# Row tiles read back in another order, MLP temporaries moved, embedding projected by head, negation ahead of the sigmoid

## The edit

There are three parts. First, the ring: the addresses of places 1 and 2 are swapped (place 1 now lies where the score vectors f2b were, place 2 where the blocks eb were), the first loads are issued in another order with other waits, and the MLP's temporaries move out of place 3's first half into the upper half of the embedding's own tile. Second, GpSimd negates a maximum ahead of the sigmoid that it took before it. Third, the projection is done by head: each 128 x 128 x 128 product with a block-diagonal weight becomes two products of a 64-row half with a 64 x 64 weight, and the four PSUM banks hold half of the rows of one head each.

```diff
-                for b, where in enumerate(((96, 112), (64, 80), (32, 48), (128, 144)))]
+                for b, where in enumerate(((96, 112), (32, 48), (64, 80), (128, 144)))]
...
-        et = at("et", [P, 8, CH], 128)
+        et = [emb[:, TPC * k:TPC * (k + 1), P:2 * P] for k in range(4)]
...
             for h in range(H):
+                sp.wait_ge(att_out[h], 16 * (T - 2))
+            sp.wait_ge(tanh_ready, H * T)
+            for c in range(KC):
+                load_ring(1, 0, c)
+            sp.wait_ge(hmax_ready, H * T)
+            load_ring(3, 2, 0)
+            sp.wait_ge(eT_filled, 2 * H * T)
+            for c in range(KC):
+                load_ring(2, 1, c)
+            sp.wait_ge(hb_ready, KC * NCH)
+            load_ring(3, 2, 1)
+            for h in range(H):
                 sp.wait_ge(att_out[h], 16 * (T - 1))
-            for c in range(KC):
-                sp.wait_ge(eT_filled, 2 * H * T)
-                load_ring(1, 0, c)
-            for c in range(KC):
-                sp.wait_ge(tanh_ready, H * T)
-                load_ring(2, 1, c)
-            for c in range(KC):
-                sp.wait_ge(hb_ready, KC * NCH)
-                load_ring(3, 2, c)
...
             def tile_d(i, m, last=False):
                 for h in range(H):
+                    negate_max(i, m, h)
                     if h < 2:
                         sigmoid(i, m, h + 2, True)
                     elif not last:
                         sigmoid(i + 1, m + 1, h - 2, True)
-                    negate_max(i, m, h)
...
+            negate_max(0, 0, 0)
+            sigmoid(0, 0, 1, False)
+            sigmoid(0, 0, 2, False)
+            negate_max(0, 0, 1)
+            sigmoid(0, 0, 3, True)
+            for h in range(2, H):
                 negate_max(0, 0, h)
-                if h + 1 < H:
-                    sigmoid(0, 0, h + 1, False)
-            sigmoid(1, 1, 0, False)
-            sigmoid(1, 1, 1, False)
-            negate_max(1, 1, 0)
-            sigmoid(1, 1, 2, True)
-            for h in range(1, H):
-                sigmoid(*((1, 1, 3) if h == 1 else (2, 2, h - 2)), True)
-                negate_max(1, 1, h)
-            for i in range(2, T - 1):
+                sigmoid(1, 1, h - 2, True)
+            for i in range(1, T - 1):
                 tile_d(i, i)
...
-                for g in range(NCH):
-                    if f == 0:
-                        pe.wait_ge(z_relu, NCH)
-                    else:
-                        pe.wait_ge(emb_ready, g + 1)
-                    for t in range(TPC):
-                        j = TPC * g + t
-                        last = pe.matmul(bank[g][:, t * P:(t + 1) * P], hb[:, f, j * P:(j + 1) * P], w_scaled[:, f])
-                    last.then_inc(emb_filled, 1)
+                if f == 0:
+                    pe.wait_ge(z_relu, NCH)
+                for g in range(2):
+                    if f > 0:
+                        pe.wait_ge(emb_ready, 2 * (g + 1))
+                    for t in range(T // 2):
+                        j = T // 2 * g + t
+
+                        for m in range(2):
+                            r = slice(m * E, (m + 1) * E)
+                            last = pe.matmul(bank[2 * g + m][:, t * E:(t + 1) * E], hb[r, f, j * P:(j + 1) * P],
+                                             w_scaled[r, f, r])
+                            if t == T // 2 - 1:
+                                last.then_inc(emb_filled, 1)
```

More of the change, by code:

```diff
@@ L352, in z_bank, with z_sums @@
             return n if n < NCH else 4 + n % 2
+        def z_sums(n):
+            return bank[z_bank(n)].rearrange("p (t n) -> p t n", t=TPC)
         def y_count(n, c):
@@ L541, in tile_d @@
                         sigmoid(i + 1, m + 1, h - 2, True)
-                    negate_max(i, m, h)
             sigmoid_part(LATE, tanh_ready, sig_ready)
-            for h in range(H):
-                negate_max(0, 0, h)
-                if h + 1 < H:
-                    sigmoid(0, 0, h + 1, False)
-            sigmoid(1, 1, 0, False)
-            sigmoid(1, 1, 1, False)
-            negate_max(1, 1, 0)
-            sigmoid(1, 1, 2, True)
-            for h in range(1, H):
-                sigmoid(*((1, 1, 3) if h == 1 else (2, 2, h - 2)), True)
-                negate_max(1, 1, h)
-            for i in range(2, T - 1):
+            negate_max(0, 0, 0)
[4 more added lines that the diff above has]
+            for h in range(2, H):
+                negate_max(0, 0, h)
+                sigmoid(1, 1, h - 2, True)
+            for i in range(1, T - 1):
                 tile_d(i, i)
@@ L778, in z_in @@
                 wait(act, hb_ready, n - 1)
-                act.activation(et[:, n % 2], bank[z_bank(n)], ACT.Exp, bias=vec[:, EMLP_B, f:f + 1]
+                act.activation(et[n % 2], z_sums(n), ACT.Exp, bias=vec[:, EMLP_B, f:f + 1]
                                ).then_inc(z_exp, 1)
-                act.activation(et[:, 2 + n % 2], bank[z_bank(n)], ACT.Relu, bias=vec[:, EMLP_B, f:f + 1]
+                act.activation(et[2 + n % 2], z_sums(n), ACT.Relu, bias=vec[:, EMLP_B, f:f + 1]
                                ).then_inc(z_relu, 1)
@@ L1176, in attend_emb @@
                 for j in range(T):
-                    if isinstance(n, int) and n == 0 and j % TPC == 0:
-                        pe.wait_ge(emb_ready, NCH * c + j // TPC + 1)
+                    if isinstance(n, int) and n == 0 and j % (T // 2) == 0:
+                        pe.wait_ge(emb_ready, NCH * c + 2 * (j // (T // 2)) + 2)
                     for m in range(2):
@@ L1612, in hidden @@
                         dve.wait_ge(xn1_act, c - XN1_DVE + 1)
-                dve.scalar_tensor_tensor(et[:, 4 + n % 2], et[:, n % 2], 1.0, xc[:, f, cs], ALU.min, ALU.add
-                                         ).then_inc(z_t, 1)
+                dve.scalar_tensor_tensor(et[n % 2], et[n % 2], 1.0, xc[:, f, cs].rearrange("p (t n) -> p t n", t=TPC),
+                                         ALU.min, ALU.add).then_inc(z_t, 1)
                 if n == NCH + 1:
@@ L1622, in hidden @@
                 dve.wait_ge(z_t, n + 1)
-                dve.scalar_tensor_tensor(hb[:, f, cs], et[:, 2 + n % 2], -1.0, et[:, 4 + n % 2], ALU.add,
-                                         ALU.add).then_inc(hb_ready, 1)
+                dve.scalar_tensor_tensor(hb[:, f, cs].rearrange("p (t n) -> p t n", t=TPC), et[2 + n % 2], -1.0,
+                                         et[n % 2], ALU.add, ALU.add).then_inc(hb_ready, 1)
             def add_emb_bias(f):
@@ L1629, in add_emb_bias @@
                 dve.wait_ge(emb_bias_ready, f + 1)
[L1630 to L1634, removed]
+                for n in range(NCH):
+                    g, h = n // 2, 2 * f + n % 2
+                    es = slice(E * (n % 2), E * (n % 2 + 1))
+                    dve.wait_ge(emb_filled, NCH * f + 2 * (g + 1))
+                    dve.tensor_tensor(emb[:, T // 2 * g:T // 2 * (g + 1), h * E:(h + 1) * E],
+                                      bank[n].rearrange("p (t n) -> p t n", t=T // 2),
+                                      emb_bias[:, f, es].unsqueeze(1).broadcast_to([P, T // 2, E]), ALU.add
                                       ).then_inc(emb_ready, 1)
```

## The computation

```python
h = relu(layernorm(x))
x = x + softmax(q @ k.T / 16 + 2 * adj) @ v         # layer 0, on h
X = relu(layernorm(x))                              # layer 1
Xw = X by head @ W                                  # 4 heads of 64
sig = sigmoid(f1[:, :, None] + f2[:, None, :])      # f1, f2: per head and node
att = masked_softmax(adj * sig, adj != 0)           # 4 x 2048 x 2048
Xn = batchnorm(att @ Xw)
emb = batchnorm(elu(Xn @ Wm.T + bm) + Xn)
Y = elu((att @ emb by head) @ W)
out = x + batchnorm(elu(Y @ Wd.T + bd) + Y)
```

## The kernel as it stood

| | us |
|---|---|
| median of three runs | 741.16 |
| the profiled execution's own time | 741.17 |
| its span | 739.4 |
| PE busy in the span | 685.2 (93%) |
| DVE busy | 562.9 (76%) |
| ACT busy | 440.5 (60%) |
| POOL busy | 233.6 (32%) |

### Its profile

How to read it: one execution, slowest core, us unless ns; L and a number is a source line. 1 busy time by engine, 2 the same in 40 slices (tenths; PEclk the granted TensorE clock), 3 DMA queues, 4 the chain that set the end, 5 groups by cost and what they waited for, 6 DMA issues and landing times.

```text
span 739.4 us, 17847 instructions
## 1 busy us (share of the span) xinstructions
PE 685.2 (93%) x7096; PEld 609.4 (82%) x7096; DVE 562.9 (76%) x949; ACT 440.5 (60%) x570; POOL 233.6 (32%) x184
## 2 busy tenths in 40 slices
PE   8999999999999967899998999999999999999895
PEld 7878888888888866788887888888885899999885
DVE  4768888888888769999999999999986734333325
ACT  4733334344334589899999999999975212121112
POOL 1600010000000044857787768584910000000000
PEclk9999999999999996999999999999999999999999
DMA  7105453443533324787777777777728499999973
GB/s 225 61 13 215 156 187 113 172 169 113 195 145 135 122 113 168 293 323 296 319 299 301 311 307 293 286 303 310 299 117 359 184 423 426 425 426 428 428 312 114
DMA packets 30664, 182.75 MB, mean 247 GB/s; under 512 B 3600, under 2 KB 9104, under 8 KB 9104
## 3 DMA queue, kind: packets, MB, share of 16 engines
q1 hardware_dynamic: 30608, 181.95, 62.4%
HBM read 100.15 MB, written 81.79 MB: 246 GB/s over the span
## 4 chain that ended last, share of the span: by engine, by line
PE 45%; issue 24%; ACT 24%; DVE 5%; POOL 1%; DMA 1%; POOLq 0%; DVEq 0%; ACTq 0%
PE banks L964 12%; PE banks L937 11%; ACT eb L707 9%; PE banks L1059 7%; ACT eb L702 5%; PE banks L1072 4%; ACT eb_more L707 4%; PE banks L946 4%; ACT eb_more L702 3%; ACT att L715 2%; PE banks L1131 1%; PE banks L923 1%; PE banks L978 1%; DVE eb_more L1461 1%; PE banks L919 1%
## 5 line engine op out<-in xcount | busy, mean ns | idle before, releaser
L1072 PE MATMUL banks<-att,xw 128*64 128x128 f32 x2048 | 125.7, 276 | 0.0
L1072 PEld LDWEIGHTS banks<-att,xw 128*64 128x64 f32 x2048 | 110.5, 137 | 10.5 <-issue 10.5
L1470 DVE COPY att<-banks 128x1536 f32<-128x1536 f32 (+1 forms) x64 | 110.2, 1723 | 7.6 <-PE banks L1059 5.9
L1059 PE MATMUL banks<-ident,eb 128*128 128x128 f32 x704 | 91.5, 285 | 23.6 <-ACT eb L707 22.5
L1181 PE MATMUL banks<-ring,emb 128*64 128x128 f32 x1920 | 109.1, 274 | 3.5 <-DMA ring<-att_dram 3.2
L1181 PEld LDWEIGHTS banks<-ring,emb 128*64 128x64 f32 x1920 | 104.5, 137 | 6.2 <-DVE scratch L1657 4.0
L1059 PEld LDWEIGHTS banks<-ident,eb 128*128 128x128 f32 x704 | 80.0, 145 | 34.8 <-ACT eb L707 28.2
L964 PE MATMUL banks<-vhl,att_hl 128*128 128x512 f32 (+1 forms) x512 | 101.9, 346 | 0.6 <-ACT att_hl L634 0.6
L1461 DVE CUSTOM_DVE_ANT_0 eb<-eb,adjt 128x2048 f32<-128x2048 f32 x43 | 99.9, 2324 | 2.7 <-POOL eb L528 2.7
L528 POOL TENSOR_SCALAR eb<-eb 128x2048 f32<-128x2048 f32 x43 | 82.1, 1909 | 47.3 <-DVE hmax L1461 45.4
L937 PE MATMUL banks<-khl,qcur 128*128 128x512 f32 x384 | 95.1, 397 | 1.6 <-DVE qhl L1267 1.6
(11 more groups left out here) (161 smaller groups left out, 927.2 us busy)
## 6 DMA issues: line engine op xcount, KB each, us to landing
att_dram<-att SPq DMA_DIRECT2D x60, 1024.0 KB, 4.8
ring<-att_dram SPq DMA_DIRECT2D x30, 2048.0 KB, 22.3
adjt<-in_adj SPq DMA_DIRECT2D x16, 1024.0 KB, 6.7
adjm_dram<-msk SPq DMA_DIRECT2D x16, 1024.0 KB, 4.8
adjt<-adjm_dram SPq DMA_DIRECT2D x16, 1024.0 KB, 7.2
x_sb<-in_x SPq DMA_DIRECT2D x4, 512.0 KB, 5.3
out<-ob SPq DMA_DIRECT2D x8, 256.0 KB, 2.2
wqkv<-in_wqT SPq DMA_DIRECT2D x1, 256.0 KB, 4.0
```

What stands on the lines that cost most here:

```text
L1059: last = pe.transpose(bank[n][:, t * P:(t + 1) * P], slot(m, h)[:, j * P:(j + 1) * P], ident[:])
L1072: last = pe.matmul(bank[4 + KC * b + c][m * E:(m + 1) * E, 0:P], xw[:, j, h * E:(h + 1) * E], att[:, h, j * P:(j + 1) * P], start=(j == 0) ...
L1470: dve.tensor_copy(att[:, h, first * CH:].rearrange("p (b n) -> p b n", b=NCH - first), banks0123[:, first:]).then_inc(attB, 1)
```

## Expected

It took ScalarE to pace attention, and TensorE to limit the last stage until the ring runs dry. 741.2 - 2.3 (negation) - 3.2 (ring), projection 0, gave 735.7 us, range 731.5 to 742.0.

## Timing with the edit

Run time went down by 1.1%.

The changed kernel took 734.04 us (median of 4 runs, 733.87 to 734.21), the kernel before 741.24 us on the same chip: a ratio of 0.989, 95% interval 0.9865 to 0.9915, or 7.2 us less.

What follows compares the result with a forecast made beforehand.

Steps and rivals of the forecast that it cites:

- the ring: Last stage: the transfer stream gets one half tile, 4.9 us, ahead, more than TensorE's 3.2 us of waiting; gain 3.2 us.
- The negation: Start of attention: negated ahead of the sigmoid, ScalarE's 2.28 us of idle time before the exponential goes; gain 2.3 us.
- The forecast of 5.5 us: Whole kernel: the gain forecast, 2.3 us at the start of attention plus 3.2 us in the last stage, projection 0.
- the terms that were too small: Forecast gains of 2.3 us at the start of attention and 3.2 us from ring transfers in the last stage.
- the 3.2 us: Last stage: TensorE's total waiting for ring transfers, all late, taken as the gain.
- the stall at the start of attention: First steps of attention: ScalarE idles 2.28 us ahead of an exponential while the negation is held; removal put at 2.3 us.
- The forecast's other condition: Attention: the sigmoid starts slightly later, which VectorE's small slack should absorb; no separate size given.
- The projection: Embedding's projection on TensorE's path, 4.0 us for each of two halves: same cost or less by head, counted 0.
- The condition: Embedding's projection: if the two row halves overlap like attention's column halves, it costs the same or less; counted 0.
- the forecast's dear case: Projection: 128-column weight loads do not overlap between row halves, 4.0 to about 7.8 us, twice; total 745.6 us; slower 0.13.

## Looking back

### Why the prediction was right, and where its terms were off

The time lay in the range and on the forecast side, 734.0 us for 735.7. The main cause is the ring: its part brings 4.4 us in the traces (4.6 us by the times), because TensorE no longer waits for transfers late in the last stage. The negation brings 2.8 us (2.5 us by the times), and the projection by head takes back 0.6 us. That makes 6.6 us; the rest of the 7.2 us lies in the last 15 us of the profiled executions and is not shown to be the change's. The forecast of 5.5 us came as close as it did partly by luck, as the terms that were too small and the projection's cost have opposite signs.

**The ring: the step was right, its size too small.** The forecast was that the stream of transfers, one half tile of 4.9 us ahead, covers all of TensorE's waiting. It does: with the ring's part alone the kernel took 736.2 us against 740.9, and with only the half tile of tile 2 moved back behind the MLP, while tiles 0 and 1 were still read early, the changed kernel rose from 734.0 to 739.5 us, with its waits for the ring back at 3.6 us. The mis-sized term is the 3.2 us, taken from the list of waits. That row counts what TensorE's matmuls stood idle with the transfer named as the last releaser. The tiles themselves were 1.1 to 1.6 us longer than the 8.23 us of an undisturbed tile, 4.2 us for three. The 1.0 us that the row lacks is in part 0.16 us more behind each MLP product; the other half of it lies around the delayed halves. The measured term is 4.4 us.

**The negation: the stall was rightly found and about rightly sized, but its place was misread.** The forecast put 2.3 us on the stall at the start of attention and said that GpSimd's order matters only there. The new order alone brought 2.5 us (738.3 against 740.9), and attention was 2.8 us shorter after. But with the new order in row tiles 0 and 1 only, the kernel took 740.2 us, and attention kept 1.1 us of the gain: a stall of 1.33 us came up in tile 2, where the old order began. With the new order from tile 8 on, nothing was gained (741.1 against 741.2). The traces read like this. With the sigmoid first, the negation often misses the gap between two of VectorE's SBUF operations and is held until the next one ends: 29 of the 54 between 300 and 536 us took over 2 us before, and none after (209 ns in the median). ScalarE's exponential can then start only one VectorE operation later. That costs nothing once ScalarE lags by that much: in the steady part of before a held negation ended at 460.62 us and its exponential started at 460.82, without idle time, and the pace was 4.37 us a step against 4.36 after. Getting into that lag is the stall, paid once, wherever the old order is met first. The forecast's other condition, that VectorE's slack takes up the later sigmoid, held: VectorE was busy for 97.9 of the 100 us from 300 to 400 before and for 99.4 after, and ScalarE for all 100 in both. So the order is needed in every tile to save what is lost in one.

The Trainium skill, in "SBUF — State Buffer", section "SBUF: two separate sides", has VectorE and GpSimd share one pair of SBUF ports as "an exclusive lock, not a bandwidth split", taken by a VectorE operation with two SBUF inputs against a GpSimd operation that reads SBUF. The trace agrees: under the mask-and-maximum, which reads two SBUF tiles, a negation of 0.2 us took 2.25 us and ended 0.06 us after it (with the new order in row tiles 0 and 1 only, in tile 2), while the sigmoid beside VectorE's copy out of PSUM kept its 1.9 us.

**The projection: counted 0, measured 0.3 us each.** The condition was that the two row halves overlap as the column halves do. They do: 64 matmul instructions start in 3.86 us where 32 started in some 3.65, one per 60 ns against one per 114. So twice the instructions eat the gain of the halves, with 0.1 us more around the bias product between them; the forecast's dear case, in which the halves do not overlap and each projection takes 7.8 us, did not come. In the page "TensorEngine Tiling (Array Packing)" of the Trainium skill, section "Key Properties", different tiles of the array can load weights and multiply in parallel, and changing the tiling mode drains the engine. The pace of 60 ns agrees with the first; that the bias product takes 0.49 us after and 0.39 us before fits the second, but no run isolates it. The projection was not undone by itself; its cost is read from the traces. It also goes with a later end of the MLP, by 0.9 us from the end of attention, of which TensorE shows no wait after.

**What the forecast did not have:** the last 15 us of the profiled execution were 0.7 us shorter after. That is not shown to be the change's (below).

### What to carry to other kernels

When a stream of transfers runs dry late, look for the stretch in which its queue idles for want of a place, and free one place more; loading earlier into the places that it already has only moves the idle time. Size the loss by the period of the late steps against that of undisturbed ones, not by the row of waits alone. A tiny GpSimd operation that another engine waits for belongs ahead of the long one, so that it slips in before VectorE's next operation with two SBUF inputs; and where all engines are close to saturated, such a delay shows as one stall and a lasting lag, so that fixing it in part of the loop brings little or nothing.

### What the runs showed of the hardware

A negation of 128 values on GpSimd takes some 0.2 us, or 2.24 to 2.36 us when VectorE's mask-and-maximum starts with it or up to 0.43 us ahead of it: all 30 of these in the kernel before ended 0.05 to 0.07 us after the mask-and-maximum. It goes the other way round too. In the trace of after, a mask-and-maximum that began at 299.70 us, while a sigmoid ran until 300.54, took 2.97 us in place of 2.28.

TensorE's granted clock at the very end differs from one profiled execution to the next. Windows over the 5.2 us of the last 32 transposes, first of the kernel before, then of after:

```profile
729.80:735.00 5.20, 5.16 (x32) 4.99 (x32) 4.71 (x9) 2.01 (x3) 0.00 (x0) 0.70 0.43 151
```

```profile
723.26:728.50 5.24, 4.12 (x32) 3.42 (x32) 5.24 (x11) 2.02 (x3) 0.00 (x0) 1.00 0.55 196
```

Before, the mean granted clock is 0.70, so that TensorE was at the lower of its two levels (1.2 GHz) for part of them, and the transposes took 5.19 us; after, it stays at the upper one (2.4 GHz) and they took 4.12 us. In both, TensorE had stood idle for 2.37 us just ahead. It is not the ring's waits that decide it: with the new order on GpSimd alone, waits and all, the transposes took 4.12 us, and with the ring's part alone, no waits left, 5.35 us at a mean clock of 0.67. What decides it stays open.
